# A tower of patch embedding, scan and routed experts: another order of the drain steps on TensorE and ScalarE

## The diff under test

On TensorE the output products (`y_ps`) become a function, `read_out`. From step 25 on they stand ahead of the gate product, of the scan's second product and of the first norm's transpose; up to step 24 they stay at the end of the step. On ScalarE the transposed normed rows are copied once, into `nT_all`, which the gate product now reads too; the tile `nT` goes. From step 25 on this copy stands ahead of the square roots, up to step 24 where the two copies stood.

```diff
@@ -130,7 +130,6 @@
         xsT = sb("xsT", [P, NPAIR, P])
         send = sb("send", [P, TILES, 2, RW])
         tag_all = sb("tag_all", [P, TILES, 2], I32)
-        nT = sb("nT", [P, P])
         h2_all = sb("h2_all", [P, TILES, D])
         nT_all = sb("nT_all", [P, TILES, P])
         stats1 = sb("stats1", [P, 6])
@@ -420,6 +419,15 @@
                 pe.wait_ge(S.gate_loaded, 16 * 2)
                 pe.transpose(rows_bank[:, 0:E], gate_raw[:], ident[0:E, 0:E]).then_inc(S.set_done, 1)
 
+            def read_out(t):
+                wait_for(pe, S.xsT_copied, t.index + 1)
+                wait_for(pe, S.h2_ready, t.index)
+                if t.index == 0:
+                    pe.wait_ge(S.late_loaded, 16 * 2)
+                for q in range(NPAIR):
+                    pe.matmul(y_ps[:, 0:D], xsT[:, q, :], c_sb[:, q, :], start=q == 0, stop=False)
+                pe.matmul(y_ps[:, 0:D], uT[:, t.slot, B:B + P], d_sb[:], start=False, stop=True).then_inc(S.y_done, 1)
+
             def step(rnd, s):
                 if t := tile(rnd, s, 5):
                     wait_for(pe, S.xs_ready, t.index + 1)
@@ -469,11 +477,13 @@
                         off = t.index * P + (q // NH) * B
                         ins = pe.matmul(tok_ps[:, 0:D], xT[:, q % NH, off:off + P], wT[:, q, :], start=q == 0, stop=q == 2 * NH - 1)
                     ins.then_inc(S.tok_done, 1)
+                if s > TILES + 1 and (t := tile(rnd, s, 5)):
+                    read_out(t)
                 if t := tile(rnd, s, 7):
                     wait_for(pe, S.nT_copied, t.index + 1)
                     if t.index == 0:
                         pe.wait_ge(S.set_copied, 5)
-                    pe.matmul(n_ps[:, 2 * P:2 * P + E], nT[:], gateT[:], start=True, stop=True).then_inc(S.gate_done, 1)
+                    pe.matmul(n_ps[:, 2 * P:2 * P + E], nT_all[:, t.index, :], gateT[:], start=True, stop=True).then_inc(S.gate_done, 1)
                 if t := tile(rnd, s, 3):
                     wait_for(pe, S.even_copied, t.index + 1)
                     pe.matmul(V[:, :, P // 2:P], a2d[:], XT[:, t.slot, :, 0:P // 2], start=False, stop=True,
@@ -482,14 +492,8 @@
                     wait_for(pe, S.u_ready, t.index + 1)
                     wait_for(pe, S.rank_read, t.index - 5)
                     pe.transpose(uT_ps[:, 0:P], u[:, t.slot, :], ident[:]).then_inc(S.uT_done, 1)
-                if t := tile(rnd, s, 5):
-                    wait_for(pe, S.xsT_copied, t.index + 1)
-                    wait_for(pe, S.h2_ready, t.index)
-                    if t.static and t.index == 0:
-                        pe.wait_ge(S.late_loaded, 16 * 2)
-                    for q in range(NPAIR):
-                        pe.matmul(y_ps[:, 0:D], xsT[:, q, :], c_sb[:, q, :], start=q == 0, stop=False)
-                    pe.matmul(y_ps[:, 0:D], uT[:, t.slot, B:B + P], d_sb[:], start=False, stop=True).then_inc(S.y_done, 1)
+                if s <= TILES + 1 and (t := tile(rnd, s, 5)):
+                    read_out(t)
 
             turn_small()
             step(0, 0)
@@ -590,10 +594,16 @@
             act.dma_start(gate_raw[:], gate_w).then_inc(S.gate_loaded, 16)
             act.dma_start(gate_b_bc[:], gate_b.unsqueeze(0).to_broadcast([P, E])).then_inc(S.gate_loaded, 16)
 
+            def copy_norm(t):
+                wait_for(act, S.nT_done, t.index + 1)
+                copy(nT_all[:, t.index, :], n_ps[:, 0:P]).then_inc(S.nT_copied, 1)
+
             def step(rnd, s):
                 if t := tile(rnd, s, 5):
                     wait_for(act, S.xsT_done, t.index + 1)
                     copy(xsT[:, :, :], XSP, scale=E2).then_inc(S.xsT_copied, 1)
+                if s > TILES + 1 and (t := tile(rnd, s, 7)):
+                    copy_norm(t)
                 if t := tile(rnd, s, 2):
                     wait_for(act, S.mom1_ready, t.index + 1)
                     act.activation(std1[:], mom1[:, 1:2], ACT.Sqrt, bias=EPS).then_inc(S.std1_ready, 1)
@@ -603,10 +613,8 @@
                 if t := tile(rnd, s, 3):
                     wait_for(act, S.even_done, t.index + 1)
                     copy(XT[:, t.slot, :, 0:P // 2], V[:, :, 0:P // 2]).then_inc(S.even_copied, 1)
-                if t := tile(rnd, s, 7):
-                    wait_for(act, S.nT_done, t.index + 1)
-                    copy(nT[:], n_ps[:, 0:P])
-                    copy(nT_all[:, bass.ds(t.index, 1), :].rearrange("p a d -> p (a d)"), n_ps[:, 0:P]).then_inc(S.nT_copied, 1)
+                if s <= TILES + 1 and (t := tile(rnd, s, 7)):
+                    copy_norm(t)
                 if t := tile(rnd, s, 3):
                     wait_for(act, S.odd_done, t.index + 1)
                     copy(XT[:, t.slot, :, P // 2:P], V[:, :, P // 2:P]).then_inc(S.odd_copied, 1)
```

## The program it belongs to

```python
def reference(x, ...):
    h = tok(x, W, b)                                   # 32 x 92 patches of 512 values -> 128
    h = h + attn(layernorm(h), init_states, A, B, C, D)
    h = h + ffn(layernorm(h), gate_w, biases, w1, w3, w2, sw1, sw3, sw2)
    return h

# attn: x_t = A-step of x_(t-1) plus u_t B, for 4 heads of 64; each head's row is divided by its
# largest absolute value, times e^2 (log_x - c + 2 in the reference);  y = x C + u D
def ffn(x, ...):                                       # xt: 2944 tokens of 128
    shared = silu(xt @ sw1) * (xt @ sw3) @ sw2
    scores = xt @ gate_w.T                             # 8 experts
    _, idx = top_k(scores + biases, 2)
    topv, _ = top_k(scores, 2)
    p = sigmoid(topv); p = p / sum(p)
    h = silu(xt @ w1[e]) * (xt @ w3[e]);  y = h @ w2[e]
    return sum over the two chosen experts of p * y + shared
```

## Baseline

| what | value |
|---|---|
| time, median of 3 runs | 238.96 us (238.89 to 239.44) |
| span of the profiled execution | 237.5 us |
| TensorE busy | 212.6 us, 89% of the span |
| VectorE busy | 175.8 us, 74% |
| ScalarE busy | 113.3 us, 48% |
| GpSimd busy | 100.1 us, 42% |
| chain that ended last | PE 83%, DVE 9%, ACT 2%, DMA 2% |

### One profiled run, no edit

One profiled execution on the slowest core, in us unless ns is written; L12 is line 12 of the kernel. 1 busy time (PEld: TensorE's weight loads), 2 busy tenths in 40 slices (PEclk: granted clock), 3 DMA queues, 4 the chain that ended last, 5 costly groups with the idle time before them and its releaser, 6 DMA issues.

```text
span 237.5 us, 6140 instructions
## 1 busy us (share of the span) xinstructions
PE 212.6 (89%) x1809; PEld 207.4 (87%) x1809; DVE 175.8 (74%) x801; ACT 113.3 (48%) x424; POOL 100.1 (42%) x122
## 2 busy tenths in 40 slices
PE   1889999999999999767999899999999999989820
PEld 1789999999999998757998899999999999989710
DVE  0567798988989898874874577777777777734995
ACT  2334656565656565656032355555555555533100
POOL 5000024545454545476400066666666666650000
PEclk9999999999999999985599999999999999999995
DMA  5498892111111111011313323333333321107944
GB/s 125 89 223 197 262 325 71 38 34 34 38 36 35 37 38 39 32 58 35 105 36 80 79 82 100 82 101 86 101 90 84 90 74 53 37 3 232 305 105 122
DMA packets 37216, 22.52 MB, mean 95 GB/s; under 512 B 16485, under 2 KB 35567, under 8 KB 37184
## 3 DMA queue, kind: packets, MB, share of 16 engines
q1 hardware_dynamic: 31712, 14.82, 23.9%
q0 software_dynamic: 3168, 6.13, 7.8%
q10 hardware_dynamic: 2304, 1.19, 1.9%
HBM read 13.88 MB, written 8.70 MB: 95 GB/s over the span
## 4 chain that ended last, share of the span: by engine, by line
PE 83%; DVE 9%; ACT 2%; DMA 2%; issue 1%; ACTq 1%; DVEq 0%
PE tok_ps L554 10%; PE y_ps L554 10%; PE tok_ps L470 9%; PE uT_ps L563 5%; PE n_ps L563 5%; PE V_ps L509 5%; PE V_ps L443 5%; PE V_ps L445 4%; PE y_ps L491 4%; PE xsT_ps L509 4%; PE V_ps L479 3%; DVE h_all L888 3%; PE xtok_ps L520 2%; PE xtok_ps L434 2%; PE V_ps L451 2%; PE y_ps L492 2%
## 5 line engine op out<-in xcount | busy, mean ns | idle before, releaser
L388 POOL DMA_INDIRECT routed<-send,slot_all x46 | 44.8, 974 | 67.3 <-ACT send L620 32.9
L393 POOL DMA_INDIRECT results<-yo,xg x53 | 52.0, 982 | 44.1 <-issue 24.0
L870 DVE COPY w_now<-w_all 128x768 f32 x53 | 39.1, 740 | 0.0
L554 PE MATMUL tok_ps<-xgT,w_now 128*128 128x128 f32 x216 | 28.7, 276 | 0.3 <-ACT xgT L578 0.3
L554 PE MATMUL y_ps<-xgT,w_now 128*128 128x128 f32 x208 | 27.5, 275 | 0.0
L578 ACT ACTIVATE XT<-V_ps 128x128 f32<-128x128 f32 x46 | 12.7, 277 | 29.9 <-PE V_ps L479 21.3
L554 PEld LDWEIGHTS tok_ps<-xgT,w_now 128*128 128x128 f32 x216 | 26.3, 192 | 0.5 <-ACT xgT L578 0.5
L470 PE MATMUL tok_ps<-wT,xT 128*128 128x128 f32 x184 | 26.5, 289 | 0.0
L554 PEld LDWEIGHTS y_ps<-xgT,w_now 128*128 128x128 f32 x208 | 25.3, 192 | 0.0
L470 PEld LDWEIGHTS tok_ps<-wT,xT 128*128 128x128 f32 x184 | 23.2, 198 | 0.1
L788 DVE TENSOR_TENSOR hid<-act_h,tok_ps 128x256 f32<-128x256 f32 x27 | 11.4, 421 | 11.1 <-ACT act_h L656 10.2
(11 more groups left out here) (153 smaller groups left out, 521.4 us busy)
## 6 DMA issues: line engine op xcount, KB each, us to landing
xg<-routed SPq DMA_DIRECT2D x53, 66.0 KB, 1.9
xin<-in_x_dram SPq DMA_DIRECT2D x16, 128.0 KB, 3.1
w_all<-in_L_ffn_w_dram SPq DMA_DIRECT2D x2, 1024.0 KB, 8.6
xin<-results SPq DMA_DIRECT2D x5, 384.0 KB, 6.6
w_all<-in_L_ffn_w_dram SPq DMA_DIRECT2D x2, 512.0 KB, 10.4
xin<-results SPq DMA_DIRECT2D x2, 512.0 KB, 8.4
results<-yo,xg POOLq DMA_INDIRECT x53, 2.3
routed<-send,slot_all POOLq DMA_INDIRECT x46, 2.3
```

The source lines that it names most:

```text
L388: pool.indirect_dma_start(out=routed, out_offset=bass.IndirectOffsetOnAxis(ap=slot_all[:, k, j:j + 1], axis=0), in_=send[:, k, j, :], in_o ...
L393: pool.indirect_dma_start(out=results, out_offset=bass.IndirectOffsetOnAxis(ap=xg[:, k % XR, D:D + 1].bitcast(I32), axis=0), in_=yo[:, k % ...
L554: ins = pe.matmul(up_ps[t.index % 2][:, q * P:(q + 1) * P], w_now[:, t.index % 3, q * P:(q + 1) * P], xgT[:, t.index % 4, :], start=True, ...
L870: dve.tensor_copy(w_now[:, k % 3, :], w_all[:, bass.ds(expert(k, words), 1), :].rearrange("p a h -> p (a h)")).then_inc(S.w_placed, 1)
```

## On the chip

Run time went down by 0.72%.

The changed kernel took 237.54 us (median of 14 runs, 236.81 to 238.25), beside 238.83 us for the kernel before (14 runs, 238.09 to 240.78). The ratio of the runs is 0.9928, with a 95% interval of 0.9905 to 0.9952. By the medians that is 1.3 us less, by the ratio 1.7 us. The span of the profiled execution went from 237.5 to 235.9 us.

The account below looks back on a forecast made before the run. The prediction took TensorE to carry most of the chain of waits, with VectorE the bound in the tower's middle. In the drain 0.95 us and some 0.2 us summed to 1.15 us; it forecast 237.7 us, range 235.2 to 238.5.

Parts of the forecast that it names:

- the first term: End of the drain: the last copy starts at about 107.95 us instead of 108.90, 0.95 us of the 1.15 us sum.
- Scores in the last step with output products at about 103.5 us instead of 103.90: Drain, last step with output products: TensorE runs products straight into the gate product, so VectorE takes scores 0.4 us earlier.
- The last copy then waits for table load and warm call alone: End of the drain: table load and warm call end at about 107.95 us instead of 108.35; the copy gains 0.95 us.
- The second copy not made gives some 0.2 us: End of the drain, behind the last copy: leaving out the second copy adds some 0.2 us to the 0.95 us.
- In the first changed step VectorE loses what TensorE gains: Step in which the root now waits behind the copy: gain and loss about equal, so nothing was counted.
- it stays high (235.4 us): Clock in and behind the drain: denser work keeps it high, shared products gain some 2 us more, about 235.4 us.
- returns at the same moment (238.4 us): Clock behind the drain: it returns at the same moment as before, half of the gain is lost, about 238.4 us.
- The slower way: First changed step: later root holds VectorE 0.9 us, clock falls a step earlier, no earlier return; about 239.9 us; slower 0.07.

## Review

### Why the prediction was right, and where it was off

The kernel became faster by 1.3 us in the medians (1.7 us by the ratio, 1.1 to 2.3 by its interval). The prediction added up 1.15 us, and its range holds the measured 237.54 us. Its sum came out, but it put the first term down to the new order, and the removed copy carried that term; to that extent the number was luck. **The main cause is that one of two copies of the transposed normed rows no longer stands between the transpose and the gate product in the drain.** Up to the start of the shared expert's first down product, behind the drain, the change gains 1.26 us in the profiled executions, in three parts:

- ScalarE's table load comes 0.44 us earlier. This comes with the removed copy: with that copy removed alone, and no order changed, the load comes 0.50 us earlier. With both copies kept and moved ahead of the square root it gains 0.13 us, with the output products alone moved 0.19 us.
- The last copy no longer waits for TensorE behind that load, 0.63 us (0.54 us idle, the rest overlap with the warm call). The kernel before has this wait because TensorE's clock is low there: with extra transposes in TensorE's waits, so that the clock stays at 1.00, it doesn't have it either. An earlier start of the shared expert's first products removes it too: with one or two copies ahead of the root (the square root of the norm) and the output products left at the end of the step, it is gone though the shared expert's first products ran at the low level (2.06 us).
- The second copy behind it is not made, 0.19 us.

With the copy removed alone the first down product starts 1.32 us earlier and the kernel's time falls by 0.9 us. With TensorE's waits filled in both kernels, the change is worth 0.65 us at the first down product, and in time 0.84 us by the medians. So about half of the gain at that product is the removed copy's own, and the rest is there only because the clock is low in the kernel before. Whether the copy removed alone would bring those 0.84 us at the full clock was not run.

The prediction's steps, one by one:

- *Scores in the last step with output products at about 103.5 us instead of 103.90.* Measured 103.46 us. The reason given for it was wrong. It counted on the copy ahead of the root and on the output products to run in the wait for it, ahead of the gate product. Counted from one event that no change touches, the scores come 0.44 us earlier in the changed kernel, and 0.50 us earlier with the copy removed alone, behind the root and with no order changed. With one copy ahead of the root and the products left at the end of the step it is 0.45 us. With two copies ahead of the root it is 0.13 us, with the products alone moved ahead 0.20 us.
- *The last copy then waits for table load and warm call alone, and starts at about 107.95 us instead of 108.90.* That step held, with 107.83 us measured; the table load starts at 106.42 instead of 106.86 us and takes 1.28 us in both. The Trainium skill, in "ScalarE: Activation LUTs", section "What ACT_TABLE_LOAD costs", gives about 1283 ns for such a load, and about 1380 ns more for a drain. The trace agrees with the load and shows no such drain: the load starts at 106.42 us, where the work ahead of it on ScalarE ends, and the warm call starts at 107.72 us, where the load ends.
- *The second copy not made gives some 0.2 us.* In the last step it measured 0.19 us. It was counted there alone, but the copy stood on the way in nearly every step of the drain, and that is where the 0.4 us at the scores came from. With the copy removed alone, the gate product's lead grew to 0.17, 0.34, 0.50, 0.50 and 0.67 us over five steps. In the sixth it was 1.33 us, because the shared expert's first products were then done before the clock fell. The two copies start 0.15 to 0.17 us apart, less than one takes (0.27 us). The same section of the Trainium skill says that back-to-back activations overlap by about 93 ns; here the overlap is 0.10 to 0.12 us.
- *In the first changed step VectorE loses what TensorE gains.* VectorE waited 0.92 us for the root there, as these lines of the trace after show, and its next sum still starts at 99.18 us instead of 99.33. So this step brought neither gain nor loss to speak of: the gate product's lead went from 0.18 us the step before to 0.12 us:

```profile
97.36 0.20 ACT L612 ACTIVATE std<-mom 128x1 f32<-128x1 f32 x1
...
97.58 0.16 DVE L734 RECIPROCAL inv<-std 128x1 f32<-128x1 f32 x1 [0.92 <-ACT std L612]
...
99.18 0.28 DVE L709 TENSOR_TENSOR h_all<-y_ps,h_all 128x128 f32<-128x128 f32 x1
```

- *The clock: it stays high (235.4 us), or returns at the same moment (238.4 us).* Neither happened in the profiled executions. Worked out from the granted clock of the stretches, it was low from 105.3 to 119.0 us before and from 106.5 to 116.8 us after. The earlier return accounts for the 0.43 us by which the first routed product gained more than the first down product: about half of the time that it saves behind that product. The price put on a clock that stays high, about 2 us on top, can be compared: with its waits filled so that the clock stays high, the changed kernel took 235.88 us, 1.7 us less than in its own runs without (1.5 us by the ratios to the kernel before). The 235.4 us don't follow from the prediction's terms: 1.15 and 2 us off 238.96 us are 235.8 us.
- *The slower way: the later root holds VectorE back and the clock falls a step earlier.* In the changed kernel it fell 1.2 us later than before. It did fall earlier in the kernel with one copy ahead of the root and the products put back (0.73 in 102 to 104 us, where the kernel before has 1.00). Its first down product was as early as in the changed kernel, since ScalarE's table load, not TensorE, sets the last copy.

By the kernel's time alone the parts can't be told apart: the ratio is 0.9960 with the copy removed alone, 0.9961 with the products alone moved, 0.9938 with two copies ahead of the root, 0.9934 with one copy ahead of it, and the intervals overlap. In the profiled executions the difference lies behind the first down product and goes with the clock. With the copy removed alone, one copy ahead of the root and two copies ahead of it, the clock returned 0.13, 1.08 and 1.42 us earlier than before, counted from that product, and the first routed product gained 0.06, 0.50 and 0.67 us on top, about half. With the products alone moved it was 2.75 us and 1.01 us. Why the clock returned when it did, and whether a copy's place saves time behind that product in other executions too, stays open.

### What to carry to other kernels

A short copy on a chain that is walked once per step counts once for each step in which nothing else is later, so look for the steps in which its reader waits, and not at its own 0.2 us. Several cures of one wait don't add up: one copy fewer, the copies ahead of the root and the products ahead brought 1.32, 0.73 and 0.19 us at the shared expert's first down product when made alone, and 1.26 us together. The first two both remove the same wait of the last copy, some 0.6 us. Where TensorE idles in pieces between two dense stages, price what follows at the low clock as well: filling those waits with transposes that nobody reads took 2.5 us off the kernel before, more than the change itself.

### What the runs showed of the hardware

Executions of the same kernel differ in the mean granted clock and in time: 32 runs of the kernel before on one chip went from 237.89 us (mean granted clock 0.973) to 240.95 us (0.945). The mean alone doesn't give the time: four of these runs at 0.962 took 238.12 to 238.23 us, four at 0.966 took 238.63 to 238.78 us. The Trainium skill, in "TensorE: Matmul & The Clock Gate", Part 1, says that the array runs at 1.2 GHz when it was idle and at 2.4 GHz when busy, and that the point of change varies from run to run. The traces agree with 0.50 and 1.00 as the only levels away from an edge. But TensorE had not been idle for long when its clock fell here. In the kernel before, with no wait of TensorE over 0.83 us in the drain, the clock fell near 105.3 us, behind a stretch from 102 to 104 us with TensorE busy 1.00 of 2.00 us; with one copy ahead of the root and the products left at the end of the step, it fell near 102.9 us, behind a stretch with 1.66 of 2.00 us. The two kernels with extra transposes in TensorE's waits, which keep to 1.00 from 100 to 120 us in the profiled executions, show what is left of the spread: 0.29 us in six runs of the kernel before, and in the changed kernel 0.33 us in five runs of six, with one run 0.65 us above these.
